# Causal masks of a split-precision attention moved from TensorE products to VectorE additions

**Profiler page.** How to read it: one execution, slowest core, us unless ns; L and a number is a source line. 1 busy time by engine, 2 the same in 40 slices (tenths; PEclk the granted TensorE clock), 3 DMA queues, 4 the chain that set the end, 5 groups by cost and what they waited for, 6 DMA issues and landing times.

```text
span 1150.3 us, 15898 instructions; the slowest of 8 cores (1142.2 to 1150.3 us)
## 1 busy us (share of the span) xinstructions
PE 1057.8 (92%) x5560; PEld 798.7 (69%) x5560; DVE 750.8 (65%) x1570; ACT 569.3 (49%) x1175; POOL 308.2 (27%) x189
## 2 busy tenths in 40 slices
PE   2988999999999999999999977789998999998858
PEld 2766677767777777777777745558885888886747
DVE  7754767767767767767777669962575235726752
ACT  3503767666666666666676665681213010216710
POOL 2113343442433524425325102050042000013310
PEclk9989999999999999999999997899998999997979
DMA  7042143243152252333323252428202003115100
GB/s 221 19 101 71 29 107 77 70 109 85 55 134 63 70 122 58 101 94 80 102 68 79 66 118 56 150 83 293 74 1 73 1 1 128 74 49 129 39 1 37
DMA packets 39469, 94.49 MB, mean 82 GB/s; under 512 B 13502, under 2 KB 14558, under 8 KB 39390
## 3 DMA queue, kind: packets, MB, share of 16 engines
q1 hardware_dynamic: 39102, 92.43, 29.4%
q0 software_dynamic: 288, 1.05, 0.3%
HBM read 47.09 MB, written 10.44 MB: 50 GB/s over the span
## 4 chain that ended last, share of the span: by engine, by line
PE 73%; DVE 12%; DMA 5%; SPq 4%; issue 3%; ACT 3%; POOL 2%; ACTq 0%; DVEq 0%; POOLq 0%
PE banks L798 16%; PE banks L1817 14%; PE banks L699 8%; PE banks L584 5%; PE banks L650 5%; PE banks L450 2%; DVE m_part L613 2%; PE banks L2051 2%; PE banks L1807 2%; PE banks L2156 2%; PE banks L1237 2%; DVE prob_lo L678 2%; PE banks L825 2%; PE banks L2125 1%; SPq L636 1%
## 5 line engine op out<-in xcount | busy, mean ns | idle before, releaser
L613 DVE TENSOR_REDUCE m_part<-banks 128x1 f32<-128x512 f32 (+3 forms) x384 | 211.7, 553 | 163.6 <-PE banks L584 80.8
L662 ACT ACTIVATE banks<-banks 128x512 f32<-128x512 f32 (+3 forms) x384 | 184.4, 480 | 160.8 <-PE banks L653 82.4
L678 DVE TENSOR_TENSOR prob_lo<-banks,prob_hi 128x512 fp32r<-128x512 f32 (+3 forms) x384 | 209.6, 546 | 15.3 <-ACT prob_hi L671 14.4
L671 ACT CAST prob_hi<-banks 128x512 fp32r<-128x512 f32 (+3 forms) x384 | 185.1, 482 | 8.3
L584 PE MATMUL banks<-kst,qst 96*128 96x512 f32 (+3 forms) x384 | 154.7, 405 | 6.8 <-DVE m_row_lo L605 2.5
L650 PE MATMUL banks<-qst,kst 98*128 98x512 f32 (+3 forms) x384 | 138.4, 361 | 9.6 <-DVE prob_lo L678 7.4
L798 PE MATMUL banks<-xt_hi,wq_hi 128*128 128x512 f32 x336 | 139.5, 415 | 1.2 <-DVE vst L905 1.2
L699 PE MATMUL banks<-prob_hi,vst 128*66 128x512 f32 (+3 forms) x384 | 134.6, 351 | 5.5 <-ACT y_out L714 4.0
L798 PE MATMUL banks<-xt_hi,wq_lo 128*128 128x512 f32 x336 | 136.3, 406 | 0.0
L798 PE MATMUL banks<-xt_lo,wq_hi 128*128 128x512 f32 x336 | 135.9, 404 | 0.0
L699 PE MATMUL banks<-prob_lo,vst 128*66 128x512 f32 (+3 forms) x384 | 130.9, 341 | 0.0
(11 more groups left out here) (276 smaller groups left out, 1972.9 us busy)
## 6 DMA issues: line engine op xcount, KB each, us to landing
wq_raw<-w_qkv_dram SPq DMA_DIRECT2D x24, 512.0 KB, 4.0
X<-x_in_dram SPq DMA_DIRECT2D x8, 1024.0 KB, 10.2
qst<-srcq_hi SPq DMA_DIRECT2D x64, 128.0 KB, 2.4
kst<-srck_hi SPq DMA_DIRECT2D x64, 128.0 KB, 2.4
w_raw<-w_base_dram SPq DMA_DIRECT2D x12, 512.0 KB, 5.4
qst<-srcq_lo SPq DMA_DIRECT2D x32, 128.0 KB, 2.4
kst<-srck_lo SPq DMA_DIRECT2D x32, 128.0 KB, 2.5
y<-y_out SPq DMA_DIRECT2D x64, 64.0 KB, 2.0
```

The source lines that it names most:

```text
L613: dve.tensor_reduce(m_part[:, j % 2, col:col + 1], max_bank(n)[:, 0:k1 - k0], AX.X, ALU.max).then_inc(SA.max_used, 1)
L662: act.activation(scores, scores, ACT.Exp, scale=SCALE_A).then_inc(SA.exp_done, 1)
L671: act.copy(phl[0][:, u % HA.ring, 0:q1 - q0], main_bank(u)[:, 0:q1 - q0]).then_inc(SA.hi_done, 1)
L678: dve.tensor_tensor(phl[1][:, u % HA.ring, 0:q1 - q0], main_bank(u)[:, 0:q1 - q0], raw(phl[0][:, u % HA.ring, 0:q1 - q0]), ALU.subtract).t ...
```

**Starting point.**

- median of 3 executions: 1154.26 us (1153.21 to 1220.25)
- the profiled execution: 1152.12 us, span of the slowest core 1150.3 us
- spans of the 8 cores: 1142.2 to 1150.3 us, granted clock 0.958 to 0.967
- PE busy: 1057.8 us, 92% of the span
- VectorE (DVE) busy: 750.8 us, 65%
- ScalarE (ACT) busy: 569.3 us, 49%
- GpSimd (POOL) busy: 308.2 us, 27%

**Reference program.**

```python
...
scores = jnp.einsum('bhqd,bhkd->bhqk', q, k) / jnp.sqrt(jnp.asarray(hd, x.dtype))
causal = jnp.tril(jnp.ones((T, T), bool))
scores = jnp.where(causal, scores, jnp.asarray(-jnp.inf, x.dtype))
attn = jax.nn.softmax(scores, axis=-1)
y = jnp.einsum('bhqk,bhkd->bhqd', attn, v)
...
```

**Change tried.** The identity-times-mask products are gone in both passes. In the first pass the diagonal tiles' `tensor_reduce` becomes a `tensor_tensor_reduce` that adds a float32 mask of the tile's width, writes the sum back to the bank and takes the maximum. In the second pass a new `dve_mask` adds a 128 x 128 float32 mask to the score bank in place, and ScalarE's exponent waits for it. `pe_scores` is issued at the end of PE's step for two steps ahead (`AHEAD = 2`); it was at the start of the step for one step ahead. `dve_mask` stands behind `dve_lo` in VectorE's step. To make room, the buffer of rotated rows `rot` is halved, and each raw weight buffer lies over the low part of its split weights; a weight load now waits for the last product that reads that low part, on the queue, and no longer for a shared raw buffer. The hunks left out rename semaphores and drop the bf16 identity.

```diff
--- before.py
+++ after.py
@@ -57,6 +57,7 @@
 STK = 3 * HDB
 EPS = 1e-5
 MASKED = -1e30
+LOWEST = -3e38
 SCALE_A = HD ** -0.5
 SCALE_ADAPTER = C ** -0.5
 SCALE_B_OUT = (NHB * HDB) ** -0.5
@@ -135,9 +136,7 @@
 
         keep = Region((nc.sbuf_base + 31) // 32 * 32)
         ident = keep("ident", [P, P], F32)
-        ident16 = keep("ident16", [P, P], BF16)
-        mask_main = keep("mask_main", [P, P], BF16)
-        mask_max = keep("mask_max", [P, P], BF16)
+        mask_main = keep("mask_main", [P, P], F32)
         at_raw = keep("at_raw", [P, CC, AK], F32)
         at = keep.split("at", [P, CC, AK])
         gate = keep("gate", [P, 1], F32)
@@ -198,13 +197,17 @@
         y = att("y", [P, T], F32)
         y_low = att("y_low", [P, T], F32)
         y_out = att("y_out", [VROW, 2, HALF], F32)
-        rot = att("rot", [P, T], F32)
+        assert att.at <= over_w
+        att = Region(over_w)
         over_tables = att.at
-        assert over_tables == over_w
         cos = att("cos", [P, T], F32)
         sin = att("sin", [P, T], F32)
-        wq = [att.split(f"wq{p}", [P, CC, P]) for p in range(3)]
-        wq_raw = att("wq_raw", [P, CC, P], F32)
+        wq, wq_raw = [], []
+        for p in range(3):
+            wq.append(att.split(f"wq{p}", [P, CC, P]))
+            wq_raw.append(Region(att.at - CC * P * 4)(f"wq_raw{p}", [P, CC, P], F32))
+        rot = att("rot", [P, HALF], F32)
+        mask_max = att("mask_max", [P, HALF], F32)
         assert att.at == over_w + (2 * T + 7 * CC * P) * 4
         qst = att("qst", [98, 4, T], F32R)
         kst = att("kst", [98, 4, T], F32R)
...
@@ -468,7 +472,7 @@
         def sp_start(sp):
 
             sp_load_x(sp, x_in.rearrange("(t p) c -> p t c", p=P))
-            sp_a_weights(sp, 0, 0, first=True)
+            sp_a_weights(sp, 0, 0)
             sp.dma_start(at_raw[:], adapter).then_inc(at_in, 16)
             sp.dma_start(cos[:], rope_cos).then_inc(tab_in, 16)
             sp.dma_start(sin[:], rope_sin).then_inc(tab_in, 16)
@@ -493,12 +497,12 @@
                                **row_minus_column).then_inc(c_set, 1)
             pool.affine_select(out=mask_main[:], in_=mask_main[:], compare_op=ALU.is_ge, fill=MASKED,
                                base=0, pattern=[[1, P]], channel_multiplier=-1).then_inc(c_set, 1)
-            pool.affine_select(out=mask_max[:], in_=mask_max[:], compare_op=ALU.is_ge, fill=MASKED,
+            pool.affine_select(out=mask_max[:, HALF - P:HALF], in_=mask_max[:, HALF - P:HALF], compare_op=ALU.is_ge, fill=MASKED,
                                **row_minus_column).then_inc(c_set, 1)
             pool.wait_ge(c_set, 7)
-            pool.memset(raw(kst[96:98, :, :]), 1.0).then_inc(SA.fill, 1)
-            pool.wait_ge(SA.fill, 1)
-            pool.memset(raw(vst[:, :, :, 2 * HD:VROW]), 1.0).then_inc(SA.fill, 1)
+            pool.memset(raw(kst[96:98, :, :]), 1.0).then_inc(c_set, 1)
+            pool.wait_ge(c_set, 8)
+            pool.memset(raw(vst[:, :, :, 2 * HD:VROW]), 1.0).then_inc(c_set, 1)
             for part in range(3):
                 pool_a_weights_lo(pool, 0, part)
 
...
@@ -579,14 +582,8 @@
             if not (first and n < 2):
                 pe.wait_ge(SA.max_used, HA.items * (4 * g) + n - 1)
             qt, k0, k1, _ = HA.max[i]
-            diag = k1 == (qt + 1) * P
-            bank = max_bank(n)
-            mm = pe.matmul(bank[:, 0:k1 - k0], qst[0:96, j % 4, qt * P:(qt + 1) * P], kst[0:96, j % 4, k0:k1],
-                           start=True, stop=True)
-            if diag:
-                mm = pe.matmul(bank[:, k1 - k0 - P:k1 - k0], ident16[:], mask_max[:], start=False, stop=True,
-                               skip_group_check=True)
-            mm.then_inc(SA.max_ready, 1)
+            pe.matmul(max_bank(n)[:, 0:k1 - k0], qst[0:96, j % 4, qt * P:(qt + 1) * P], kst[0:96, j % 4, k0:k1],
+                      start=True, stop=True).then_inc(SA.max_ready, 1)
 
         def dve_max(dve, g, v, first=False, last=False):
 
@@ -608,10 +605,14 @@
             if last and j >= 4:
                 return
             n = max_index(j, i, first)
-            _, k0, k1, col = HA.max[i]
+            qt, k0, k1, col = HA.max[i]
             dve.wait_ge(SA.max_ready, HA.items * hb + n + 1)
-            dve.tensor_reduce(m_part[:, j % 2, col:col + 1], max_bank(n)[:, 0:k1 - k0], AX.X,
-                              ALU.max).then_inc(SA.max_used, 1)
+            scores, to = max_bank(n)[:, 0:k1 - k0], m_part[:, j % 2, col:col + 1]
+            if k1 == (qt + 1) * P:
+                dve.tensor_tensor_reduce(out=scores, in0=scores, in1=mask_max[:, HALF - (k1 - k0):HALF], scale=1.0,
+                                         scalar=LOWEST, op0=ALU.add, op1=ALU.max, accum_out=to).then_inc(SA.max_used, 1)
+            else:
+                dve.tensor_reduce(to, scores, AX.X, ALU.max).then_inc(SA.max_used, 1)
             if i == HA.n - 1:
                 lo, n2 = 4, 4
                 dve.wait_ge(SA.max_used, HA.items * hb + n + 1)
@@ -645,20 +646,35 @@
             if u >= HA.banks:
                 pe.wait_ge(SA.lo_done, u - HA.banks + 1)
             kt, q0, q1 = HA.main[c]
-            diag = q0 == kt * P
             bank = main_bank(u)
-            mm = pe.matmul(bank[:, 0:q1 - q0], kst[:, j % 4, kt * P:(kt + 1) * P], qst[:, j % 4, q0:q1],
-                           start=True, stop=True)
-            if diag:
-                mm = pe.matmul(bank[:, 0:P], ident16[:], mask_main[:], start=False, stop=True, skip_group_check=True)
-            mm.then_inc(SA.st_ready, 1)
+            pe.matmul(bank[:, 0:q1 - q0], kst[:, j % 4, kt * P:(kt + 1) * P], qst[:, j % 4, q0:q1],
+                      start=True, stop=True).then_inc(SA.st_ready, 1)
+
+        def masks_before(k):
+
+            return sum(HA.main[i % HA.n][0] * P == HA.main[i % HA.n][1] for i in range(k))
+
+        MASKS = masks_before(HA.slots)
+
+        def dve_mask(dve, g, k):
+
+            kt, q0, q1 = HA.main[k % HA.n]
+            u = HA.slots * g + k
+            if q0 != kt * P:
+                return
+            dve.wait_ge(SA.st_ready, u + 1)
+            diagonal = main_bank(u)[:, 0:P]
+            dve.tensor_tensor(diagonal, diagonal, mask_main[:], ALU.add).then_inc(SA.masked, 1)
 
         def act_exp(act, g, k):
 
             kt, q0, q1 = HA.main[k % HA.n]
             u = HA.slots * g + k
             scores = main_bank(u)[:, 0:q1 - q0]
-            act.wait_ge(SA.st_ready, u + 1)
+            if q0 == kt * P:
+                act.wait_ge(SA.masked, MASKS * g + masks_before(k + 1))
+            else:
+                act.wait_ge(SA.st_ready, u + 1)
             act.activation(scores, scores, ACT.Exp, scale=SCALE_A).then_inc(SA.exp_done, 1)
 
         def act_hi(act, g, k):
@@ -753,6 +769,7 @@
         ROPE_DVE_AT, ROPE_HI_AT = (1, 8, 15, 22), (4, 11, 18, 25)
         ADAPTER_KEYS_DVE, VALUES_AT = 27, (39, 40)
         RECIPROCALS = 6
+        AHEAD = 2
         WEIGHTS, STACKS = (16, 30, 36), (27, 29, 39, 1)
         DENOMINATORS, STORE, ADAPTER_STORE = 4, 14, 41
         PROJECTION = 3 * CC
@@ -938,10 +955,10 @@
 
             n, cols = rope_count(g, i), slice(i % 2 * HALF, (i % 2 + 1) * HALF)
             dve.wait_ge(SA.raw_in, n)
-            dve.wait_ge(rope_done, n - 2)
-            dve.stream_shuffle(rot[:, cols], turn[:, cols], [(i + HD // 2) % HD for i in range(HD)]).then_inc(turned, 1)
+            dve.wait_ge(rope_done, n - 1)
+            dve.stream_shuffle(rot[:], turn[:, cols], [(i + HD // 2) % HD for i in range(HD)]).then_inc(turned, 1)
             dve.wait_ge(turned, n)
-            dve.tensor_tensor(rot[:, cols], rot[:, cols], sin[:, cols], ALU.mult).then_inc(sin_done, 1)
+            dve.tensor_tensor(rot[:], rot[:], sin[:, cols], ALU.mult).then_inc(sin_done, 1)
 
 
 
...
@@ -1002,38 +1019,33 @@
             pool.tensor_tensor(turn[:, cols], turn[:, cols], cos[:, cols], ALU.mult).then_inc(cos_done, 1)
             pool.wait_ge(cos_done, n)
             pool.wait_ge(sin_done, n)
-            pool.tensor_tensor(turn[:, cols], turn[:, cols], rot[:, cols], ALU.add).then_inc(rope_done, 1)
+            pool.tensor_tensor(turn[:, cols], turn[:, cols], rot[:], ALU.add).then_inc(rope_done, 1)
             pool.wait_ge(SA.src_hi, n)
             pool.tensor_tensor(src[p][1][:, cols], turn[:, cols], raw(src[p][0][:, cols]), ALU.subtract).then_inc(SA.src_lo, 1)
 
-        def sp_a_weights(sp, g, p, first=False):
-
-            n = 3 * g + p
-            if not first:
-                sp.wait_ge(SA.w_lo, n)
-            sp.dma_start(wq_raw[:], w_qkv[g, p]).then_inc(SA.w_in, 16)
+        def sp_a_weights(sp, g, p):
+
+            if g:
+                sp.wait_ge(SA.proj_done, proj_count(g - 1, (Q1, K1, V1)[p]))
+                if p:
+                    sp.wait_ge(akv_mm, 2 * (g - 1) + p)
+            sp.dma_start(wq_raw[p][:], w_qkv[g, p]).then_inc(SA.w_in[p], 16)
 
         def act_a_weights_hi(act, g, p):
 
```

(47 more changed lines are left out.)

**Outcome.** Change in run time: -1.2%.

The changed kernel takes 1140.15 us (median of 4, 1138.59 to 1141.42) against 1154.37 us. The ratio is 0.988, 95% interval 0.986 to 0.990: 14 us faster, less than the 20 us forecast and inside the range. Executions in which one half of the chip ran at a lower clock are left out of all ratios here.

The account below looks back on a forecast made before the run. PE was taken to bound the first attention in the seven groups with projections. 1154 - 33 (mask products) + 8 (VectorE stalls) + 5 (last group's additions) = 1134 us, 8 times in 10 between 1110 and 1162.

Parts of the forecast that it names:

- PE bounds the seven groups, and the mask products lie on its path: First attention, seven groups with projections: PE busy 99.6 of 100 us, VectorE 74.5; mask products 2.9% on each chain line.
- Removing the products saves 33 us, all on the path: Both mask products, 16 per head, leave PE: 1.2 us of a 20.2 us head, 33 us over 28 heads.
- VectorE's added work causes stalls of 8 us in the seven groups: Seven groups: VectorE's 17.3 us per head against PE's 19.0 stalls some steps, 0.3 us per head, 8 us.
- Masked maxima cost what plain ones do: First pass, diagonal tiles: maxima with a mask taken as unchanged, like the two-operand 512-wide subtraction, 678 ns against 690.
- The last group loses 5 us to VectorE's 32 additions: Last group, without projections: 32 additions of 0.28 us make 9 us, of which 5 count.
- The weight loads and the half-sized rotation buffer stay off the path: Weight loads' new waits and the half-sized rotation buffer: off the path, with no term in the sum.
- Strongest other side: Masked maxima take 0.3 us more, VectorE bounds at 19.7 us per head, PE's clock falls: 1180 us; over 2% slower 0.17.

**Why the prediction came out right, and which of its steps did not.**

The main cause of the measured 14 us is the removal of 512 mask products from PE, which bounds seven of the eight groups of the first attention. With the products left out and nothing in their place, the kernel took 1127.2 us against 1155.2, 27 to 28 us less. About half of this is given back: 5 us by the new place of the scores (with that alone the kernel before took 1160.2 us), and 6 to 8 us by VectorE's main masks (without any masks, in the new order, it took 1131.8 to 1134.1 us against 1140.2). That leaves 14 to 17 us, and 14 were measured. The prediction had the direction and the right bound; that it came within 6 us owes something to luck. It priced PE's saved work in the seven groups at 33 us where it was 38, put the waits that come back at nothing where they were 14, and left out the cost of the new order, which its guess for VectorE's stalls happened to cover.

Point by point, with stretches as medians of the eight cores:

- *PE bounds the seven groups, and the mask products lie on its path.* Right: PE was busy 541.7 of 550 us, and the seven groups went from 575.0 to 558.9 us.
- *Removing the products saves 33 us, all on the path.* The mis-sized term. With the products left out and nothing else changed the seven groups shortened by 24.7 us. PE's busy time there fell by 38 us (567.2 to 528.9), more than 33, but its idle time rose by 14 (7.7 to 21.5): the step that failed is that nothing would take the place of PE in the chain. Of the 14 us, 6 are waits for the key rows of the next group's first head (1.6 to 7.6 us, mean of the eight cores), 4 for the rows of row maxima (1.3 to 5.2), 2 for a copy of results out of PSUM (0.4 to 2.8) and 1.5 for a score bank (3.2 to 4.7). The first has a chain of its own, once per group: queries and keys are projected, rotated, split and sent in six transfers, the keys' last, before the first product. In the changed kernel these transfers were issued 0.6 us apart and the last landed 2.4 us later, delays that do not shorten with PE's steps. Sending the three query transfers two steps sooner in the changed kernel took the wait for the keys (6.1 us in seven waits) away and 8 us from the time, 1132.3 us. The other three waits were not tried.
- *VectorE's added work causes stalls of 8 us in the seven groups.* The sum was right by luck: 8.6 us were measured (24.7 saved, 16.1 left), but only 3.8 of them by VectorE's masks. The other 4.8 lie between the kernels without masks in the old and the new order, which differ in the place of the scores and in the weight buffers; the order alone, on the kernel before, cost 2.2 us there, and whether the rest comes from the buffers or from an order that costs more on shorter steps is open. The prediction did not price the order at all, though the diff shows that the scores now need the bank that is freed one step later.
- *Masked maxima cost what plain ones do.* Right: 697 against 690 ns. Missing was the second instruction, an accumulator read of 137 ns, which overlaps the next instruction. With plain maxima the changed kernel took 1141.1 us against 1140.2.
- *The last group loses 5 us to VectorE's 32 additions.* It lost 4.4, and the additions are the larger part: without masks in the new order it took 90.5 us against 93.9, so 3.4. The order cost 2.0 more (91.5 against 89.5), and the products taken from PE gave back only 1.3 (88.2 against 89.5). A half of the additions' time was a guess of the prediction's, and the order it left out here too.
- *The weight loads and the half-sized rotation buffer stay off the path.* Not tried alone. The kernel with only the maxima's masks moved has these buffers too and took 1138.8 us, what half the products' price predicts, so there nothing is missing for them.
- *Strongest other side: VectorE becomes the bound and the clock falls, 1180 us.* The masked maxima did not take 0.3 us more, and the granted clock stayed at 1.00 from 100 to 650 us, though PE idled 24 us, so it did not come in the seven groups. In the last group the clock did fall, from a mean of 0.85 to 0.74, and PE was busy for 74 us instead of 69 with 64 products fewer. This cost little: in the changed kernel two cores had 0.82 there, idled longer (24 us instead of 19 to 23) and took 93.0 and 93.5 us, the six others at 0.73 to 0.78 took 93.4 to 94.8. From these cores I estimate that the clock's part of the 4.4 us is about 1. Why the clock fell is not shown.

The change is two halves of unequal worth. With only the maxima's masks moved, the main ones left on PE and the scores in their old place, the kernel took 1138.8 us, no more than the whole change. Moving the main masks saved about as much on PE as their additions and the order that came with them gave back.

**What to carry to other kernels.**

A chain that is all one engine says what that engine's work costs, not what its removal saves. Here 38 us less work of PE in seven groups became 25 us less time. So look for the chains of fixed delays (issue, transfer, eviction) that meet it once per stage, and discount the saving by how little slack they have. Price a change of order as a term of its own: ask which buffer's release each early issue now needs. Where a change has two halves, cost them apart; the half that needs no reordering may hold all of the gain. And where a stage lasts 90 us and its cores differ by 5, read it on all cores before a few microseconds are given to a cause.

**What the runs showed of the hardware.**

The recorded durations of consecutive VectorE instructions overlap here, so added work is cheaper than its rows say. A 128x128 addition recorded with 0.28 to 0.29 us held the engine for 0.20. With the 256 additions and no other mask VectorE was busy 798.1 us, with no mask at all in the same order 745.4: 53 us, where the rows would make 74. The Trainium skill, in "VectorE: DVE Perf Modes", section "Two Vector instructions with no wait between them", says that an operation with an accumulator output is two instructions, the operation and a read of the accumulator. This trace agrees: 256 masked maxima, 256 reads of 137 ns each. In the lines above the read started in the same hundredth of a microsecond as the next subtraction, and with all of the reads left out the kernel was no faster.

Thinly spread gaps did not lower TensorE's clock: with 24 us idle in 550 the granted clock was 1.00, the upper of its two levels (2.4 GHz). In the changed kernel's last group, with PE busy 74 of 94 us, its mean was 0.73, between the two levels.
